# A graph network kernel: another order of work in the node update, matmuls that fill TensorE's idle time, and the first edge loads moved ahead

**Trace summary.** One profiled execution on the slowest core, in us unless ns is written; L12 is line 12 of the kernel. 1 busy time (PEld: TensorE's weight loads), 2 busy tenths in 40 slices (PEclk: granted clock), 3 DMA queues, 4 the chain that ended last, 5 costly groups with the idle time before them and its releaser, 6 DMA issues. The chain is left out here.

```text
span 1076.9 us, 44973 instructions
## 1 busy us (share of the span) xinstructions
PE 965.3 (90%) x14477; PEld 751.4 (70%) x14477; DVE 840.5 (78%) x3103; ACT 805.4 (75%) x1229; POOL 525.2 (49%) x679
## 2 busy tenths in 40 slices
PE   1378999999999999999999956699999999999996
PEld 1146777777777777777777746467777777777776
DVE  8797889898888888888888867556666666666657
ACT  2566888888888888888888835467777777777754
POOL 5357767677666666666763042622222222222227
PEclk9999999999999999999999978699999999999999
DMA  8162212122121211122211200889999999999942
GB/s 207 40 100 46 48 40 44 42 42 43 41 43 39 44 40 43 40 43 42 43 40 28 65 19 2 255 259 306 306 304 305 306 301 308 302 303 305 304 154 60
DMA packets 156539, 142.75 MB, mean 133 GB/s; under 512 B 36780, under 2 KB 148677, under 8 KB 156401
## 3 DMA queue, kind: packets, MB, share of 16 engines
q1 hardware_dynamic: 140721, 119.56, 36.1%
q0 software_dynamic: 12560, 21.10, 9.4%
q10 hardware_dynamic: 3220, 1.61, 0.7%
HBM read 134.45 MB, written 7.78 MB: 132 GB/s over the span
## 5 line engine op out<-in xcount | busy, mean ns | idle before, releaser
L753 POOL DMA_INDIRECT g_rows<-h_dram,g_src x360 | 348.9, 969 | 162.0 <-issue 109.7
L836 DVE TENSOR_SCALAR hot_key<-iota,w_keys 128x294 bf16<-128x294 f16 (+4 forms) x1600 | 412.0, 325 | 12.2 <-DVE w_keys L832 0.4
L901 PE MATMUL ps_counts<-hot_key,hot_src 128*128 128x294 bf16 (+3 forms) x2240 | 299.8, 273 | 11.0 <-issue 10.5
L963 ACT CAST counts<-ps_counts 128x784 f16<-128x784 f32 x320 | 261.2, 816 | 32.3 <-PE ps_counts L901 30.1
L952 ACT ACTIVATE hot_src<-ps_wsq 128x640 bf16<-128x640 f32 x320 | 226.3, 707 | 67.0 <-DVE w_keys L832 46.6
L876 PE MATMUL ps_sums<-h,counts 128*128 128x194 bf16 x1960 | 253.9, 246 | 0.6 <-ACT parts L940 0.6
L1131 ACT ACTIVATE sums<-ps_square,low_bias 128x1024 f16<-128x1024 f32 x202 | 225.5, 1117 | 18.2 <-PE ps_square L1081 13.5
L901 PEld LDWEIGHTS ps_counts<-hot_key,hot_src 128*128 128x128 bf16 x2240 | 192.2, 98 | 59.0 <-issue 21.1
L1228 POOL TENSOR_TENSOR sums<-sums,zsrc 128x128 f32<-128x128 f32 x202 | 82.3, 408 | 273.2 <-DVE zsrc L1170 273.2
L876 PEld LDWEIGHTS ps_sums<-h,counts 128*128 128x128 f16 x1960 | 165.7, 97 | 39.6 <-ACT counts L963 0.8
L1089 PEld LDWEIGHTS ps_z<-zpart,sums 128*128 128x128 f16 x4848 | 139.2, 96 | 47.5 <-issue 42.5
(11 more groups left out here) (227 smaller groups left out, 792.4 us busy)
## 6 DMA issues: line engine op xcount, KB each, us to landing
et<-in_edge_attr_2x_dram SPq DMA_DIRECT2D x202, 512.0 KB, 4.7
square<-lows_dram SPq DMA_DIRECT2D x404, 5.0 KB
g_rows<-h_dram,g_src POOLq DMA_INDIRECT x360
w_rows<-rows_dram SPq DMA_DIRECT2D x320, 10.0 KB
h_dram<-h POOLq DMA_DIRECT2D x7, 339.5 KB, 8.0
lows_dram<-lows SPq DMA_DIRECT2D x5, 402.8 KB
rows_dram<-rows SPq DMA_DIRECT2D x4, 402.8 KB
out_dram<-tmp SPq DMA_DIRECT2D x3, 512.0 KB
```

The source lines that it names most:

```text
L753: pool.indirect_dma_start(g_rows[:, q % 2, c, :], None, m["h3_dram"], bass.IndirectOffsetOnAxis(g_src[:, q, c:c + 1].bitcast(U32), 0)).the ...
L836: last = nc.vector.tensor_scalar(hot_key[:, i % OS, AT[j]:AT[j + 1]], iota[:, lo * T:hi * T], float(i % KM * KS), keys[:, i % 2, j:j + 1], ...
L901: last = nc.tensor.matmul(ps_counts[i % BS][:, b, (lo - b * WB) * T:(hi - b * WB) * T], hot_src[:, i % OS, j, :], hot_key[:, i % OS, at:at ...
L963: nc.scalar.copy(counts[:, half, :, i * WD:(i + 1) * WD].rearrange("p c (b d) -> p c b d", b=2), ps_counts[i % BS][:, :, 0:WB * T].rearran ...
```

**Starting point.**

| what | value |
|---|---|
| median of 3 runs | 1087.0 us (1080.29 to 1087.15) |
| the profiled execution's own time | 1078.72 us |
| its span in the trace | 1076.9 us |
| busy shares of the span | TensorE 90%, VectorE 78%, ScalarE 75%, GpSimd 49% |
| TensorE busy, 750 to 850 us | 99.60 of 100 us, granted clock 1.00 |
| TensorE busy, 624 to 663 us | 25.01 of 39 us, mean granted clock 0.82 |
| granted clock, 635 to 645 us | 0.50 |
| TensorE busy, 663 to 673 us | 0.35 of 10 us, granted clock 0.62 |
| granted clock, 673 to 687 us | 0.50 |
| DMA throughput, 682 to 687 us | 338 GB/s |
| DMA throughput, 750 to 850 us | 306 GB/s |

**Computes.**

```python
def reference(x, src, dst, e, W, b):
    h = relu(layernorm(x))
    # layer 0: mean over incoming edges, then a projection
    summed = segment_sum(h[src], dst); deg = segment_sum(1, dst)
    x = x + concat([h, summed / maximum(deg, 1)], 1) @ W + b
    h = relu(layernorm(x))
    # layer 1: e has two rows of 64 per edge
    zmax = max(h, axis=-1)
    q = 0.95 * zmax[src] * e[:, 1] + e[:, 0]
    z_new = 0.2 * h + 0.8 * segment_sum(q, dst) / (segment_sum(e[:, 1], dst) + 1e-6)
    return x + where(deg > 0, z_new, h)
```

**Modification.**

- `window_sums`: the bias is added to x by VectorE, seven adds of 128x448, one ahead of each of the first seven steps of the last tile's one-hots. GpSimd did this at the beginning of the node update.
- `_update_nodes`: GpSimd has no more work there but fills and the iota that `block_sums` did, and the clearing of `acc`. The matmul of the regularity check goes from the beginning of TensorE's program to its end, and VectorE's two instructions on it go behind the last reduction.
- TensorE executes matmuls of 512 columns whose results nobody reads: 12 at the beginning of the update, 2 after each projection but the last, 24 at its end, and 12 in `block_sums` between the two transposes of z.
- The 8 edge buffers `et` are allocated ahead of the update, and loaded by the sync engine's queue during it. The first 8 steps of the loads in `block_sums` fetch only the index tiles. The two transfers of z go from the sync engine's queue to ScalarE's.

```diff
@@ -102,6 +102,7 @@
 WHOLE = float(3 << 22)
 assert SL * ST == N and SL + 3 <= P and SL == 2 * LM + 1
 HG = 8
+IDLE_BEGIN, IDLE_GROUP, IDLE_END, IDLE_Z = 12, 2, 24, 12
 HQ = SB * SN // HG
 assert HQ * HG == SB * SN and HQ <= P and (SN - 1) * SE == (HQ * HG - SB) * SH and HG == 2 * SB and 2 * SB * SW == P
 assert (SN - 2) % ER == 0 and WN % KM == 0
@@ -153,6 +154,10 @@
             prepare(nc, sem, m, x, W, b, src, dst)
             window_sums(nc, sem, m, src, dst)
         m["acc"] = sb("acc", [P, 2, NP])
+        m["et"] = sb("et", [P, ER, SB, SJ, F2])
+        m["edges_in"] = [sem(f"b_edges_in{k}") for k in range(ER)]
+        m["edge"] = edge
+        m["square"], m["z_tiles"], m["iota64"] = sb("square", [4 * RT, ER // 2, SQ], FP16), sb("z_tiles", [ST, P]), sb("iota64_i", [P, D], I32)
         update_nodes(nc, sem, m, True)
         irregular = nc.values_load(m["irregular"][0:1, 0:1], min_val=0, max_val=8 * P)
         with nc.If(irregular > 0):
@@ -824,8 +829,11 @@
                     dve.wait_ge(g_steps, u + 1)
                     nc.vector.tensor_tensor(m["sums"][:, bass.ds(u, 1), 0:H1], g_parts[:, 0:H1].unsqueeze(1), g_parts[:, H1:2 * H1].unsqueeze(1), ALU.add).then_inc(g_added, 1)
 
-                def one_hots(t, u=None, q=None):
+                def one_hots(t, u=None, q=None, bias=False):
                     for i in range(WT):
+                        if bias and i < T // TG:
+                            xs = m["xs"][:, i * TG:(i + 1) * TG, :]
+                            nc.vector.tensor_tensor(xs, xs, m["bias"][:].unsqueeze(1).to_broadcast([P, TG, D]), ALU.add)
                         if u is not None and i == 0:
                             group_hot(u, q)
                         dve.wait_ge(squared, t * WT + (i + 1 + WS))
@@ -849,7 +857,7 @@
                     for q in range(QG):
                         one_hots(u * QG + (q + 2), u, q)
                 one_hots(NW - 2)
-                one_hots(NW - 1)
+                one_hots(NW - 1, bias=True)
                 judge_starts()
                 add_parts(GT)
 
@@ -990,9 +998,8 @@
             return ctx.enter_context(nc.psum_tensor(name, [P, 512], F32))
 
         acc = m["acc"]
-        et = sb("et", [P, ER, SB, SJ, F2])
-        square = sb("square", [4 * RT, ER // 2, SQ], FP16)
-        iota_i = sb("iota64_i", [P, D], I32)
+        et = m["et"]
+        square, z_tiles, iota_i = m["square"], m["z_tiles"], m["iota64"]
         iota = sb("iota64", [P, D])
         rel = m["rel"]
 
@@ -1000,7 +1007,6 @@
         zrest = sb("zrest", [P, 3, ST])
         zstep = sb("zstep", [P, 2, ST])
         z_turned = sb("z_turned", [T, P])
-        z_tiles = sb("z_tiles", [ST, P])
         flat = m["sums"][:].rearrange("p t f -> p (t f)")
         hot_dst = flat[:, 0:EH * SK * 2 * SW].rearrange("p (b j a w) -> p b j a w", j=SK, a=2, w=SW)
         at_lo = EH * SK * 2 * SW
@@ -1013,11 +1019,11 @@
         ps_z = [ps(f"ps_z{i}") for i in range(2)]
         ps_both = [ps(f"ps_both{i}") for i in range(2)]
         ps_acc, ps_turn = [k[:, 0:256] for k in ps_both], [k[:, 256:512] for k in ps_both]
-        consts, z_split, rel_masked = (sem("b_" + k) for k in ("consts", "z_split", "rel_masked"))
+        z_split, rel_masked = (sem("b_" + k) for k in ("z_split", "rel_masked"))
         z_turns, z_steps, z_moved = (sem("b_" + k) for k in ("z_turns", "z_steps", "z_moved"))
-        rest, h_scaled, square_zero, placed = sem("b_rest"), sem("b_h_scaled"), sem("b_square_zero"), sem("b_placed")
+        rest, h_scaled, placed = sem("b_rest"), sem("b_h_scaled"), sem("b_placed")
         part_out, part_turned = sem("b_part_out"), sem("b_part_turned")
-        edges_in = [sem(f"b_edges_in{k}") for k in range(ER)]
+        edges_in = m["edges_in"]
         squares_in = [sem(f"b_squares_in{k}") for k in range(ER)]
         squared, z_ready, hots_made = (sem("b_" + k) for k in ("squared", "z_ready", "hots_made"))
 
@@ -1044,20 +1050,14 @@
             @block.sync
             def _(sp):
                 sp.sem_inc(summed, ER)
-                sp.wait_ge(z_steps, 1)
-                sp.dma_start(m["z_flat_dram"].rearrange("(t p) -> t p", p=P), z_turned[:]).then_inc(z_moved, 16)
-                sp.wait_ge(z_moved, 16)
-                sp.wait_ge(square_zero, 1)
-                sp.dma_start(z_tiles[:, 0:SL], m["z_flat_dram"][0:N].rearrange("(t l) -> t l", l=SL)).then_inc(z_moved, 16)
-                sp.wait_ge(square_zero, 2)
-
                 def load(s, r):
                     sp.wait_ge(summed, s + 1)
                     for k in range(2):
                         at = (2 * (r % 2) + k) * RT
                         sp.dma_start(square[at:at + SR, r // 2, :], m["lows_dram"][:, bass.ds(first_edge(s) + k * SQ, SQ)]).then_inc(squares_in[r], 16)
-                    sp.dma_start(et[:, r, :, :, :].rearrange("p b j f -> p b (j f)"),
-                                 rows[bass.ds(first_edge(s), SE), :].rearrange("(b p j) f -> p b (j f)", p=P, j=SJ)).then_inc(edges_in[r], 16)
+                    if not (isinstance(s, int) and s < ER):
+                        sp.dma_start(et[:, r, :, :, :].rearrange("p b j f -> p b (j f)"),
+                                     rows[bass.ds(first_edge(s), SE), :].rearrange("(b p j) f -> p b (j f)", p=P, j=SJ)).then_inc(edges_in[r], 16)
 
                 blocks(sp, load, 0, 0)
 
@@ -1068,6 +1068,9 @@
                 pe.sem_inc(part_out, 2)
                 pe.sem_inc(acc_added, 2)
                 nc.tensor.transpose(ps_turn[0][0:T, 0:P], m["z"][:], m["ident"][:]).then_inc(z_turns, 1)
+                flat_h = m["h3"][:].rearrange("p t f -> p (t f)")
+                for _ in range(IDLE_Z):
+                    nc.tensor.matmul(ps_square[:, 0:512], flat_h[:, 0:P], flat_h[:, P:P + 512], start=True, stop=True)
                 pe.wait_ge(z_moved, 32)
                 nc.tensor.transpose(ps_turn[1][:, 0:ST], z_tiles[:], m["ident"][0:ST, 0:ST]).then_inc(z_turns, 1)
 
@@ -1124,6 +1127,10 @@
             def _(act):
                 act.sem_inc(z_spread, 2)
                 act.sem_inc(part_turned, 2)
+                act.wait_ge(z_steps, 1)
+                act.dma_start(m["z_flat_dram"].rearrange("(t p) -> t p", p=P), z_turned[:]).then_inc(z_moved, 16)
+                act.wait_ge(z_moved, 16)
+                act.dma_start(z_tiles[:, 0:SL], m["z_flat_dram"][0:N].rearrange("(t l) -> t l", l=SL)).then_inc(z_moved, 16)
 
                 def one_hot(s, r):
                     act.wait_ge(squared, s + 1)
@@ -1149,7 +1156,6 @@
                 dve.sem_inc(z_ready, 2)
                 dve.wait_ge(z_turns, 1)
                 nc.vector.tensor_copy(z_turned[:], ps_turn[0][0:T, 0:P]).then_inc(z_steps, 1)
-                dve.wait_ge(consts, 1)
                 nc.vector.tensor_copy(iota[:], iota_i[:]).then_inc(z_steps, 1)
                 dve.wait_ge(z_turns, 2)
                 nc.vector.tensor_tensor(zrest[:, 0, :], ps_turn[1][:, 0:ST], m["far"][:], ALU.add).then_inc(z_steps, 1)
@@ -1209,9 +1215,6 @@
 
             @block.gpsimd
             def _(pool):
-                nc.gpsimd.iota(iota_i[:], [[1, D]], base=0, channel_multiplier=0).then_inc(consts, 1)
-                nc.gpsimd.memset(z_tiles[:], 0.0).then_inc(square_zero, 1)
-                nc.gpsimd.memset(square[:].rearrange("p r e -> p (r e)").bitcast(F32), 0.0).then_inc(square_zero, 1)
                 nc.gpsimd.affine_select(out=rel[:, SN - 1, :, :], in_=rel[:, SN - 1, :, :], compare_op=ALU.is_ge, fill=-1.0,
                                         base=-SO, pattern=[[SH, SB], [1, SJ]], channel_multiplier=SJ).then_inc(rel_masked, 1)
 
@@ -1319,7 +1322,18 @@
     ps_judge = ctx.enter_context(nc.psum_tensor(f"{n}ps_judge", [1, 2], F32))
     total, total_sq, rstd = (m["stat"][:, i, :] for i in range(3))
     cat = m["sums"]
+    ps_idle = ctx.enter_context(nc.psum_tensor(f"{n}ps_idle", [P, 512], F32))
     with nc.Block() as block:
+        if judge:
+            @block.sync
+            def _(sp):
+                rows = m["edge"].rearrange("e a f -> e (a f)")
+                for k in range(ER):
+                    sp.dma_start(m["et"][:, k, :, :, :].rearrange("p b j f -> p b (j f)"),
+                                 rows[k * SE:(k + 1) * SE, :].rearrange("(b p j) f -> p b (j f)", p=P, j=SJ)).then_inc(m["edges_in"][k], 16)
+                for k in range(ER):
+                    sp.wait_ge(m["edges_in"][k], 16)
+
         @block.vector
         def _(dve):
             nc.vector.tensor_copy(m["deg"][:].unsqueeze(2), m["sums"][:, :, D:H1]).then_inc(deg_done, 1)
@@ -1337,15 +1351,12 @@
 
                 nc.vector.reduce_sum(counted[:, 0:1], m["bad"][:], AX.X).then_inc(deg_summed, 1)
                 nc.vector.reduce_sum(counted[:, 1:2], m["deg"][:], AX.X).then_inc(deg_summed, 1)
-                dve.wait_ge(deg_total, 1)
-                nc.vector.tensor_scalar(lost[:, 0:1], ps_judge[:, 1:2], float(E), None, ALU.not_equal).then_inc(judged, 1)
-                dve.wait_ge(judged, 1)
```

(38 more changed lines are left out.)

**Outcome.** Change in run time: -1.2%.

| | median, us | lowest to highest, us | runs |
|---|---|---|---|
| before | 1087.61 | 1077.32 to 1091.71 | 12 |
| changed | 1072.07 | 1070.48 to 1074.19 | 12 |

The ratio is 0.9878, with a 95% interval of 0.9851 to 0.9905: the changed kernel is faster by 1.2%. Two things stand in this table. The time fell by more than the two profiled executions show (1078.72 us before, 1073.24 us after). And the spread fell: 14.4 us before, 3.7 us after. The execution of before that was profiled is one of its short ones, so a part of what the change removes is not in that profile at all.

A forecast was written before the change was run, and what follows sets the result against it. The prediction took the node update as a one-engine-at-a-time chain with TensorE mostly waiting, VectorE limiting after the first centring add. It summed 9.5 + 3.0 - 2.3 - 0.3 = 9.9 us, plus perhaps 1 us, giving 1076.0 us, range 1068 to 1081.

The forecast's parts named there:

- VectorE freed of GpSimd's adds, TensorE freed of the check: Start of the node update: scalings fall from 8.54 to 4.4 us, transposes begin after the first; first centring add 9.5 us sooner.
- The filled clock brings nothing more in this part: Node update from the first centring add on: VectorE is the limit at its old pace, so filling matmuls gain nothing.
- The index tiles 3.5 us sooner, less 0.5 us for the fills: Beginning of the block sums: index tiles no longer queue with edge loads, fills delay z's second transpose; 3.0 us gained.
- The preloaded edges bring nothing beyond that: nobody waited for them: Block sums: loading edges early gains nothing beyond the 3.0 us from the earlier index tiles.
- The bias in the last tile: Window sums: seven bias adds of 0.62 us on VectorE, each 0.4 us beyond its idle time, cost 2.3 us.
- The late check: Regularity check moved to the end: costs 0.3 us.
- The warmer first blocks: First blocks of the block sums: a warmer TensorE may add 1 us, though GpSimd's scaling of h limits these.
- the way to a slower kernel that the prediction named: Update's beginning and branch: 4 MB of edges delay code fetches, 15 us in all, ending at 1091 us; slower's chance 0.05.

**Why the predicted time was near, and its sum was not.**

The prediction said 1076.0 us, in a range of 1068 to 1081 us; the measured median is 1072.07 us, from 1087.61 us. The time lies in the range, but one large term was missing from the sum, one was lost again at a place that it didn't look at, and one sentence was wrong outright. So the nearness is in part luck: the missing term, TensorE's clock in the executions that weren't profiled, is worth some 8 us of gain, and the late start behind the branch, which the sum didn't have either, costs 3 us.

**The main cause.** The gain has two parts of about the same size. One is TensorE's clock in the node update. In the kernel before, TensorE stood idle ahead of the update's transposes and the clock fell to 0.50; in the two executions that were profiled it rose again during the transposes. That it doesn't in the long ones is inferred, since none of this kernel's long executions was profiled; a long one of the new order without fills was, and its clock stayed at 0.50. On one chip 11 of 25 executions ran at a mean granted clock of 0.973 to 0.977 and took 1082.2 us on average, and 14 at 0.960 to 0.966 took 1091.1 us. Matmuls that fill the idle time, put into the old order with nothing else changed, brought all ten runs to 1080.3 to 1084.4 us. The other part is the order of the work and the early edges. They shorten every execution: without any fills the changed kernel took 1068.8 us where the clock rose by itself, against 1082.2 us for the short group of the kernel before on the same chip. Of these 13.4 us the new order with late edges, at 1075.4 us, brings 6.8 us, and the early edges bring 6.6 us. The fills behind the update's last projection and between the transposes of z took some of that back. For the 12 runs of each kernel that were measured first, an estimate from the times alone: before, two short runs (1077.32 and 1080.29 us, mean 1078.8) and ten long ones give a mean of 1086.9 us, so the clock accounts for 1086.9 - 1078.8 = 8.1 us, and all the rest for 1078.8 - 1072.1 = 6.7 us. The 1078.8 us rest on two runs, so this split is rough. The two profiles, neither of a long execution, give the rest as 54.7 - 44.3 = 10.3 us from the beginning of the update to the first product of a block, less 1.5 us for the bias adds: 8.8 us, where the terms of the prediction give 10.9 us.

**VectorE freed of GpSimd's adds, TensorE freed of the check: right.** The prediction put the first centring add 9.5 us sooner. From the beginning of the update it fell from 16.6 to 6.4 us, by 10.2 us: 4.7 us in the seven scalings (8.54 to 3.84 us), 1.3 us ahead of them, and 4.2 us behind them, where the transposes no longer wait (in the old order the fills alone took 1.6 us off this last part). The seven scalings took 3.84 us, less than the 4.4 us assumed from a neighbour's 0.62 us. The prediction says that this neighbour ran once GpSimd had ended. GpSimd's bias adds had ended, but its memset ran from 641.97 to 652.52 us, over the neighbour at 649.30 us; so the adds matter here, and not that GpSimd is busy. Smaller operations had been held up as well: the one that takes the maximum of deg and 1, 128x49, took 1.01 us before and 0.19 us after. The Trainium skill, "SBUF — State Buffer", section "Who interferes with whom", says that a VectorE instruction with two SBUF inputs contends with a GpSimd instruction that reads SBUF, and not with one that only writes it. The trace agrees in both halves: 1.22 us for a scaling beside GpSimd's adds, 0.55 us without them and with a GpSimd fill running for most of them.

**"The filled clock brings nothing more in this part": wrong, the step that failed.** It was read from the one profiled execution, in which the clock came back at about 648 us, by itself, after 4 us of work. There the sentence nearly holds: from the first centring add to the last instruction of the update it took 21.5 us before and 22.1 us with the change. With the new order, no fills and late edges, another execution stayed at 0.50 through all of the update. A group of tiles then took 4.38 us and was TensorE's, and not 2.9 us and VectorE's, and the update took 37.7 us, against 28.3 us in an execution of the new order, with late edges and no fills too, in which the clock rose. The times of before, 1080.29 us beside 1087.0 and 1087.15 us, and the profiled execution at 1078.72 us, already said that the profile was not the typical execution; the prediction gave them no term. The Trainium skill, "TensorE: Matmul & The Clock Gate", section "What's actually happening", calls the throttled level the default, which activity releases; the filled runs agree with it, and the 29.9 us out of 30 in which TensorE was busy at 0.50 show that the busy time in a profile doesn't tell whether it will be released.

**The index tiles 3.5 us sooner, less 0.5 us for the fills: the mechanism was right, the sum was not.** From the second transpose of z to the z products it went from 5.8 to 2.2 us, by 3.6 us. But from the last instruction of the update to those products the changed kernel took 12.2 us, and the kernel before 12.0 us. TensorE's first instruction behind the branch came 5.0 us after VectorE's last one, instead of 2.0 us, and its second transpose 5.0 us after the first, instead of 4.2 us. So the fills there cost 0.8 us and not 0.5 us, and the 3.0 us of the late start had no term in the sum. With the 24 fills at the end of the update and the 12 between the transposes left out, both losses were gone: 8.3 us from the update to the products, and 1068.8 us for the kernel, in all four runs within 0.3 us, beside 1074.9 us for the changed kernel on the same chip. Of these 6.1 us the traces find 3.8 us between the beginning of the update and the first product of a block; the rest is not explained. The traces also show what TensorE's first instruction waits for. It is late (5.0 to 5.5 us after VectorE's last one) in the four profiles of three kernels with 48 or 60 fills ahead of the branch, and not (2.0 to 2.1 us) in those with 24 or none; and it is late even where TensorE had been idle for 11.9 us. In all eleven profiles a 16 KB fetch of instructions begins on DMA queue q8, 2.1 to 2.2 us after VectorE's last instruction. Where TensorE is on time, its first instruction comes just ahead of that fetch. In the four late profiles it begins 2.0 us after that fetch has ended: at 667.72 us after 665.70 us in the changed kernel, and at 673.55 after 671.53, 670.30 after 668.28 and 676.95 after 674.94 us in the others. The fetches took 0.93, 1.05, 1.40 and 1.39 us, and the first instructions came 5.0, 5.1, 5.5 and 5.5 us after VectorE's last. So TensorE waits for this code. That the code it needs isn't loaded yet in the kernels with more fills, because of their length or of where the branch lies in them, is inferred. The Trainium skill, "Runtime: NRT & Kernel Launch", section "Instruction fetch mechanics", says that a taken branch to code outside the window that is loaded must wait for a fetch; the four profiles agree with it.

**"The preloaded edges bring nothing beyond that: nobody waited for them": right for the old order, wrong for the new one.** The change also moved z's two transfers to ScalarE's queue, so that the edges no longer wait behind them. With the edges loaded in the block sums and the new order kept, the round trip of z took 10.2 to 10.4 us instead of 4.2 us, beside a DMA of 345 to 347 GB/s. With z put ahead of the edges it took 4.1 us, but then the index tiles came 5.1 us later. Only the early loads clear both: on one chip, and among the runs at a clock of 0.979 to 0.982, the new order took 1075.4 us with late edges and 1068.8 us with early ones. The Trainium skill, "DMA: Bandwidth & Descriptors", section "Issuing engines are not separate DMA queues", says that transfers from any engine's queue share the same 16 DMA engines and interleave; the trace agrees, with 4.3 us between the two issues of z beside the edges and 1.5 us without them.

**What was added.** The bias in the last tile was put at 2.3 us and cost 1.5 us: a step grew from 1.63 to 1.84 us. The late check was put at 0.3 us and cost 0.25 us. The warmer first blocks were put at 1 us: from the z products to the first product of a block it went from 4.7 to 3.7 us, of which 0.6 us are there without fills as well (4.1 us). The edges held up no engine's entry into the update: GpSimd's first instruction there comes 0.3 us after VectorE's last one of the window sums, before and after, so the way to a slower kernel that the prediction named, edges that stall every engine at both places, wasn't taken there. Behind the branch it wasn't either: with early edges and no more than 24 fills TensorE starts 2.0 to 2.1 us after VectorE's last instruction, as before, and with late edges and 48 fills 5.5 us. (The terms give 1087.0 - 9.9 - 1 = 1076.1 us, which was rounded to 1076.0.)

**What to carry to other kernels.**

Where runs of one kernel spread by more than a half per cent, sort them by the mean granted clock before you read the profile: the profiled execution may be of the short group, and then the term that a change can win in the others is not in it. A few matmuls in a gap can be enough to keep the clock (24 in this update); the 36 others cost 4.5 us up to the z products and gave back 0.7 us behind them. When a small transfer on the critical path is moved to another queue, look at what its old place held back: here 4 MB of edge loads that then ran beside it.

**What was not expected of the hardware.**

- TensorE stayed at 0.50 of its clock for 30 us in which the profile shows it busy for 29.9 us, with float32 transposes and projections of small tiles; in other executions of such kernels it rose after some 4 us of them. No run here tells what decides it.
- Behind a branch TensorE began 5.0 to 5.5 us after VectorE's last instruction ahead of it in kernels with 48 or 60 additional matmuls in front, idle or not, and 2.0 to 2.1 us after it in the others; GpSimd began 1.2 to 1.3 us after it in all. In the late kernels TensorE's first instruction came 2.0 us after the end of a 16 KB fetch of instructions (four profiles, 2.01 to 2.02 us).
- Two transfers of 24.5 KB, one behind the other, took 10.4 us between the instruction that feeds them and the one that waits for them, beside 4 MB of loads on another engine's queue, and 4.1 us without those.
